# Transposing 24 columns instead of 128 zero-padded ones in a fused attention and expert kernel

### Which function is being tuned?

```python
scores = jnp.einsum('bhqd,bhkd->bhqk', Q, K) / scale
scores = jnp.where(mask, scores, NEG_INF)
attention = jax.nn.softmax(scores, axis=-1)
heads_out = jnp.einsum('bhqk,bhkd->bhqd', attention, V)
```

### What was edited?

NP shrinks from 128 to 3 x 8 = 24 columns for each query tile. `pe_maxima` transposes these 24 columns alone into the first 24 partitions of the PSUM bank. `pool_pad`, its semaphore and the wait of GpSimd for the end of the gated units in front of it go away. The four GpSimd instructions of `pool_maxima` write the same values in a layout with another stride.

```diff
-            t.NP = tile(m, "NP", [128, 2, 128], BF16)
+            t.NP = tile(m, "NP", [128, 2, 3, 8], BF16)
...
             pe.wait_ge(s_np, 2 * n + hh + 1)
-            pe.wait_ge(s_pad, L + 1)
             for qt in range(2):
-                ins = tensor.transpose(PSH[:, bk, 128 * qt:128 * qt + 128], t.NP[:, qt, :], identb[:, :])
+                ins = tensor.transpose(PSH[0:24, bk, 128 * qt:128 * qt + 128],
+                                       t.NP[:, qt, :, :].rearrange("p a h -> p (a h)"), identb[:, :])
             ins.then_inc(s_ntr, 1)
...
-            parts = [t.NP[:, :, 8 * a:8 * a + 8] for a in range(3)]
             pool.wait_ge(s_mx, 16 * n + 8 * hh + 8)
             pool.wait_ge(s_ntr, i)
-            gpsimd.tensor_copy(parts[0], v).then_inc(*pool.tick())
+            gpsimd.tensor_copy(t.NP[:, :, 0, :], v).then_inc(*pool.tick())
...
-        def pool_pad(L):
-
-            gpsimd.memset(TL[L].NP[:, :, 24:128], 0.0).then_inc(s_pad, 1)
...
         def pool_program():
             pool_setup()
-            pool_pad(0)
...
             pool_low(1, 1, 1)
-            pool.wait_ge(s_gu, NCH)
-            pool_pad(1)
             pool_maxima(1, 0, 0)
```

More of the change, by code:

```diff
@@ L339, in build @@
         d_n = [[sem(f"d_n{i}{j}") for j in range(3)] for i in range(2)]
-        d_i, s_iv, s_pad = sem("d_i"), sem("s_iv"), sem("s_pad")
+        d_i, s_iv = sem("d_i"), sem("s_iv")
         s_av, s_pen, s_var, s_rs, s_xn, s_xb = (sem(n) for n in ("s_av", "s_pen", "s_var", "s_rs", "s_xn", "s_xb"))
@@ L1649, in pool_maxima @@
             v = t.NM[b % 2][:, :, 8 * hh:8 * hh + 8]
-            parts = [t.NP[:, :, 8 * a:8 * a + 8] for a in range(3)]
             pool.wait_ge(s_mx, 16 * n + 8 * hh + 8)
             pool.wait_ge(s_ntr, i)
-            gpsimd.tensor_copy(parts[0], v).then_inc(*pool.tick())
+            gpsimd.tensor_copy(t.NP[:, :, 0, :], v).then_inc(*pool.tick())
             pool.wait_ge(*pool.last())
-            gpsimd.tensor_tensor(t.NR[:, :, :], v, parts[0], ALU.subtract).then_inc(*pool.tick())
+            gpsimd.tensor_tensor(t.NR[:, :, :], v, t.NP[:, :, 0, :], ALU.subtract).then_inc(*pool.tick())
             pool.wait_ge(*pool.last())
-            gpsimd.tensor_copy(parts[1], t.NR[:, :, :]).then_inc(*pool.tick())
+            gpsimd.tensor_copy(t.NP[:, :, 1, :], t.NR[:, :, :]).then_inc(*pool.tick())
             pool.wait_ge(*pool.last())
-            gpsimd.tensor_tensor(parts[2], t.NR[:, :, :], parts[1], ALU.subtract).then_inc(s_np, 1)
-        def pool_pad(L):
-            gpsimd.memset(TL[L].NP[:, :, 24:128], 0.0).then_inc(s_pad, 1)
+            gpsimd.tensor_tensor(t.NP[:, :, 2, :], t.NR[:, :, :], t.NP[:, :, 1, :], ALU.subtract).then_inc(s_np, 1)
         def pool_scatter(g, i):
```

### What did one profiled run look like?

The page is one execution under the profiler, slowest core; times in us unless marked ns, Lnnn a source line. Parts: engine busy times, 40 slices in busy tenths (PEclk is TensorE's granted clock), DMA queues, the critical chain, the costliest instruction groups (busy, mean ns, idle before and its releaser), DMA issues.

```text
span 1272.5 us, 25177 instructions
## 1 busy us (share of the span) xinstructions
PE 1194.9 (94%) x9260; PEld 857.0 (67%) x9260; DVE 893.5 (70%) x2680; ACT 709.6 (56%) x1197; POOL 482.1 (38%) x677
## 2 busy tenths in 40 slices
PE   7799999999999989999999979999999999988998
PEld 6477677776777654444458866677677677578987
DVE  4677777876787646589999865777877868652333
ACT  2455555555555538899873326666566566622221
POOL 5444334443343000067000434444643643323555
PEclk9999999999999999999999999999999999999999
DMA  6423333233422041000004553445455342148973
GB/s 187 136 81 105 93 96 110 83 112 99 125 86 62 11 141 43 1 1 2 1 1 133 157 167 110 121 137 165 126 160 150 106 138 78 52 151 250 306 195 36
DMA packets 121942, 137.22 MB, mean 108 GB/s; under 512 B 12882, under 2 KB 116428, under 8 KB 121798
## 3 DMA queue, kind: packets, MB, share of 16 engines
q1 hardware_dynamic: 111888, 125.98, 33.4%
q0 software_dynamic: 7296, 8.15, 3.5%
q10 hardware_dynamic: 2634, 1.49, 0.5%
HBM read 58.42 MB, written 27.36 MB: 67 GB/s over the span
## 4 chain that ended last, share of the span: by engine, by line
PE 53%; DVE 7%; issue 4%; ACT 2%; POOL 2%; SPq 1%; DMA 1%; ACTq 0%; POOLq 0%; DVEq 0%
PE PS L669 14%; PE PS L715 6%; PE PS L470 5%; PE PS L410 5%; PE PS L453 4%; PE PS L429 4%; PE PS L683 3%; PE PS L724 2%; PE PS L502 2%; PE PS L528 2%; PE PS L417 2%; DVE NM L1119 1%; PE PS L546 1%; ACT P L839 1%; PE PS L511 1%
## 5 line engine op out<-in xcount | busy, mean ns | idle before, releaser
L839 ACT ACTIVATE P<-PS 128x512 f32<-128x512 f32 x512 | 302.6, 602 | 162.3 <-PE PS L456 88.1
L1116 DVE CUSTOM_DVE_ANT_0 MX<-PS,NQ 128x256 bf16<-128x256 f32 x512 | 192.5, 418 | 67.9 <-PE PS L429 67.8
L453 PE MATMUL PS<-QS,KS 99*128 99x256 bf16 x1024 | 226.3, 274 | 7.8 <-ACT P L839 6.7
L1119 DVE TENSOR_REDUCE NM<-PS 128x2 f32<-128x512 f32 x256 | 173.4, 685 | 71.7 <-PE PS L429 70.5
L429 PE MATMUL PS<-KS,QS 96*128 96x256 bf16 x1024 | 196.5, 274 | 24.0 <-DVE NM L1116 14.5
L429 PEld LDWEIGHTS PS<-KS,QS 96*128 96x128 bf16 x1024 | 86.7, 97 | 89.3 <-DVE NM L1116 27.0
L470 PE MATMUL PS<-P,V 128*32 128x256 f32 x2048 | 138.3, 388 | 1.5 <-ACT P L839 1.5
L453 PEld LDWEIGHTS PS<-QS,KS 99*128 99x128 bf16 x1024 | 96.0, 99 | 50.3 <-ACT P L839 20.5
L456 PE MATMUL PS<-NK,identb 128*128 128x256 bf16 x512 | 127.9, 274 | 0.0
L669 PE MATMUL PS<-XNT,wup 128*128 128x512 f16 x576 | 124.9, 379 | 0.0
L669 PEld LDWEIGHTS PS<-XNT,wup 128*128 128x128 f16 x576 | 56.2, 98 | 67.4
(11 more groups left out here) (234 smaller groups left out, 2466.7 us busy)
## 6 DMA issues: line engine op xcount, KB each, us to landing
KS<-PP SPq DMA_DIRECT2D x192, 128.0 KB, 3.0
QS<-PP SPq DMA_DIRECT2D x192, 128.0 KB, 2.4
WH<-in_wex SPq DMA_DIRECT2D x16, 768.0 KB, 8.0
WG<-in_wex SPq DMA_DIRECT2D x10, 768.0 KB, 5.3
bufd<-bias_row SPq DMA_DIRECT2D x5, 1032.0 KB, 12.4
XB<-in_x SPq DMA_DIRECT2D x16, 256.0 KB, 3.5
CT<-in_ctxT SPq DMA_DIRECT2D x16, 256.0 KB, 3.8
x1d<-XB SPq DMA_DIRECT2D x16, 256.0 KB, 2.1
```

What stands on the lines that cost most here:

```text
L453: ins = tensor.matmul(o, t.KS[b % 3][0:99, h, 128 * kt:128 * kt + 128], t.QS[b % 3][0:99, h, :], start=True, stop=(L == 1))
L839: scalar.activation(t.P[h % 8][:, :, :], PS[:, h % 2, :].rearrange("p (k n) -> p k n", k=2), ACT.Exp).then_inc(s_ex, 1)
L1116: ins = vector.tensor_tensor_reduce(t.MX[:, 2 * (h % 2) + qt, :], PS[:, bk, 256 * qt:256 * qt + 256], t.NQ[b % 4][:, qt, :], -1.0, 1.0e30, ...
L1119: ins = vector.tensor_reduce(nm[:, :, h], PS[:, bk, :].rearrange("p (t n) -> p t n", t=2), X, ALU.max, negate=True)
```

### How long did it take before?

| | before |
|---|---|
| median of 3 runs | 1276.68 us |
| lowest and highest | 1273.72 and 1276.89 us |
| time of the profiled execution | 1273.72 us |
| its span in the profile | 1272.5 us |
| granted TensorE clock, share of full | 0.992 |
| TensorE matmul busy | 1194.9 us (94%) |
| VectorE busy | 893.5 us (70%) |
| ScalarE busy | 709.6 us (56%) |
| GpSimd busy | 482.1 us (38%) |

### What was predicted before the run?

The prediction took TensorE as the busiest engine, with 53% of the chain. To 1276.68 us before it added about 7 us, the chain's share of 64 x 0.2 = 12.8 us, for 1283.5 us, range 1275 to 1291.

### What happened to the run time?

Slower: a run takes 0.89% more time than it did.

| | before | after |
|---|---|---|
| median | 1275.57 us (4 runs) | 1286.85 us (4 runs) |
| lowest to highest | 1273.72 to 1276.89 us | 1285.56 to 1288.77 us |
| span of the profiled execution | 1272.5 us | 1284.1 us |

The change makes the kernel slower: 1.0089 times the time of before, 95% interval [1.0074, 1.0104], or 11.3 us. The time of before is over four runs here, one more than in the 1276.68 us given ahead of the prediction.

The account below looks back on a forecast made before the run.

Parts of the forecast that it names:

- The price of a pair: Attention stages, 64 pairs of narrowed transposes on TensorE: 0.2 us more each, 12.8 us if all is on the path.
- the way in: Entry from score matmuls to a pair of narrow transposes on TensorE: 0.10 us added.
- the way out: Leaving a pair of narrow transposes for the next matmul on TensorE: about 0.10 us added.
- The share that reaches the end: Of 12.8 us added on TensorE, its chain share, a little over half, reaches the end: about 7 us.
- The removed parts: Zero fill, one GpSimd instruction per layer on an engine with 2% of the chain, and transposes' unused columns: small gain.
- The rival: Narrow transposes on TensorE: no drain, shorter loads, fill gone; 1276 or at best 1272 us; chances 0.22 same, 0.08 faster.

### Why was the prediction right in direction and short in size?

**Main cause.** The change makes TensorE change over between work on all columns of the array and work on a part of them, twice at each of the 64 pairs of transposes. Each change-over costs 0.09 to 0.10 us, and the trace shows that across it the next weights aren't loaded while the last matmul runs. With only the transposes narrowed, from 128 to 24 columns, and all else of the old kernel kept, the kernel took 1285.20 us against 1275.24 us before; the whole change took 1286.85 us against 1275.57 us.

**The price of a pair: right.** The forecast took 0.10 us on the way in and about 0.10 us on the way out from what the old trace shows around the value products of 32 columns. Measured at the pairs: 0.200 in place of 0.109 us in, and 0.214 in place of 0.114 us out, so 0.19 us a pair and 64 x 0.19 = 12.2 us in all. The way out was the weaker of the two readings, as the old row behind the value products puts the idle time of the weight load down to VectorE and not to TensorE itself; the pairs bear it out, with no such wait.

**The share that reaches the end: the step that failed.** The forecast cut the sum of 12.8 us to about 7 us by TensorE's share of the chain of waits, a little over half. In the trace of the changed kernel the two attention stages grew by 4.7 and 5.0 us, 9.7 of 12.2 us or 80%, and with only the transposes narrowed by 10.6 us or 87%. The share of the chain is an average over the whole kernel and counts the time in which TensorE was the last engine; it isn't the odds that a delay on TensorE reaches the end. In the stages where the pairs stand TensorE was busy 399.27 of 426 us (attention of layer 0) and 341.20 of 360 us (attention of layer 1), 94 and 95%, which leaves little slack to absorb a delay. With 94% as the factor the forecast would have been 12.8 x 0.94 = 12.0 us. That is nearer to the measured 11.3 us than 7 us, but above what the stages grew by, and about 1 us of the 11.3 us came from elsewhere. That the busy share is the right factor is an argument from this one kernel; no run tested it.

**What was not foreseen: about 1 us from the clock.** Behind the last attention batch 20 fill-in matmuls, which keep TensorE busy while it waits, ran in 2.48 us before and in 4.10 us after. From 1145.2 to 1148.4 us, within them, the granted clock was 0.50 (1.2 GHz), where before it was 1.00 (2.4 GHz) around these matmuls. From the transposes of the last batch's normalised rows to the matmuls behind the ranks it took 5.67 us before (1132.60 to 1138.27) and 6.80 us after (1142.69 to 1149.49), 1.1 us more. The 20 matmuls were slow in all four profiles with transposes of 24 or 64 columns in their old place in layer 1, and in none of the four others, though all eight have a stretch at the lower clock some us later. TensorE was as busy in the 5 us around their beginning (3.62 us before at a clock of 1.00, 3.53 us after at 0.81). Why the clock drops there was not settled; that it came with the change-overs is a coincidence in eight profiles, one for each kernel, and not a mechanism shown.

**The removed parts: right that they are worth nothing.** The zero fill, its semaphore and GpSimd's wait were left in place in a run that narrowed only the transposes: 1285.20 us, 1.0080 times before [1.0053, 1.0107], against 1.0089 times for the whole change. No gain from their removal can be seen. Nor is a narrow transpose any shorter, as the forecast had it: 218 ns at the median before, 219 ns after.

**The rival, that a bfloat16 transpose behaves like the free one-column float32 one: false.** The narrow bfloat16 ones pay, and the load got shorter, 98 to 90 ns, for nothing. The forecast gave the rival 1272 to 1276 us.

**What makes the price is a class of widths, and not how long the load takes or the transpose itself.** With 96 columns the kernel took 1274.96 us (0.9994 times before), though its loads of 123 ns were the longest; with 64 columns it took 1286.39 us. Where between 64 and 96 the border lies was not tried. And when the transposes stood right behind the value products of 32 columns, 24 and 128 columns took 1300.27 and 1301.95 us. There the wide ones started 0.31 us behind the last value product and the narrow ones 0.20 us: narrow work next to narrow work pays no change-over of its own. The Trainium skill, TensorEngine Tiling (Array Packing), Key Properties, has a rule for such change-overs: "Changing tiling mode (not just tile) drains the TensorE". The trace agrees, with load and matmul starting together at 154.00 and 154.01 us where before the load came 0.11 us ahead. The same page of the Trainium skill lists, under Available Configurations, parts of 32, 64 and 128 columns. That 64 columns pay and 96 don't agrees with it.

**Half the pairs, about half the price.** With 24 columns in layer 1 only the kernel took 1281.94 us against 1275.28 us, 6.7 us more, and the attention of layer 1 grew by 5.9 us while that of layer 0 grew by 0.6 us.

### What carries over to other kernels?

Zero padding that keeps a matmul's weights at the full width (96 columns were enough here, 64 were not) can be cheaper than the exact shape: here 24 columns in place of 128 left a transpose as long as it was (218 and 219 ns) and cost about 0.19 us a pair. If narrow work is wanted, put it next to other narrow work, so that the change-over is shared, but measure the new order too: here the move itself cost 27 us, far more than the change-overs. To judge how much of a delay reaches the end, look at how busy the engine is in the stages where the delay stands (94% here, where 80 to 87% of the delay was passed on), and not at the engine's share of the whole chain (53%).

### What did the runs show of the hardware that was not expected?

- Weight loads aren't ordered by their width: 24 columns 90 ns, 128 columns 98 ns, 64 columns 106 ns, 96 columns 123 ns (bfloat16, medians of 128). The Trainium skill, TensorE: Matmul & The Clock Gate, Weight-path perf modes, has a fast load for exactly 128 weights that are not float32. The 98 ns for 128 columns against 123 ns for 96 agree with it.
- One-column float32 transposes keep the 0.11 us rhythm of their neighbours (139.72 us load, 139.83 us matmul, next 139.94 us), unlike bfloat16 ones of 24 columns. Which of type and width decides was not tried apart. The float32 value products of 32 columns do pay: their first matmul starts 0.20 us behind the one ahead in place of 0.11 us, at the median of 128 groups.
- Behind the last attention batch 20 matmuls fell on a stretch at the lower granted clock in all four kernels with transposes of 24 or 64 columns in their old place in layer 1, where they took 3.73 to 4.61 us in place of 2.48 us, and in none of the four others. A later such stretch stands in all eight. The cause is open.
